# Routing the last three chunks inside the first twelve expert tiles, with split weights read back per tile

## The diff under test

The graph loop has no steps past its last chunk any more. Once 17 chunks have their destinations, VectorE makes a first table of 12 tiles that are already full. Their work starts after the last graph matmul, and the rest of the routing of chunks 17 to 19 is put between the steps of these tiles, on every engine; a second table lists the other 35. The weights are loaded, split and stored to DRAM (both parts) during the first two chunks, one or two experts at a time, by ScalarE and GpSimd. Each tile reads 512 KB of split first weights and 512 KB of split second weights from there into two buffers each. The affine of the third norm, once folded into the weights, is applied to each tile on VectorE. The tiles of the fixed start, 4 before, are 12.

```diff
+    EARLY = 12
+    KNOWN = LAST - 2
+    split_dram = nc.dram_tensor("split_weights", [E, P, 2, 2, H], F32, kind="Internal").ap()
...
+        PREP = [[(0, 0), (1, 1)], [(2, 0), (3, 1)], [(4, 0), (5, 1)], [(6, 1)], [(7, 1)]]
...
+        up_bank = [bank[0], ps_x, ps_g, bank[1]]
+        x_bank, y_bank, y_turn = ps_n3, ps_n2, ps_w
+        route_turn = ps_l[:, P:4 * P]
+        route_ranks = ps_l[:, 64:64 + 5 * E]
...
# SyncE, in the graph loop
+                    r = prepared(k.c, i, 2) if k.fixed else None
+                    if r is not None:
+                        sp.wait_ge(w_rest_ready, r + 1)
+                        for e, b in PREP[r]:
+                            sp.dma_start(split_dram[e, :, :, 0, :], w_high[b][:].bitcast(F32)).then_inc(w_stored, 16)
+                            sp.dma_start(split_dram[e, :, :, 1, :], w_rest[b][:].bitcast(F32)).then_inc(w_stored, 16)
...
+            def load_w(k, part, w, here):
+
+                e = sp.value_load(entry(early_e, tab_e, k), min_val=0, max_val=E - 1)
+                sp.dma_start(w[:, k.s, :, :].bitcast(F32).rearrange("p x h -> p (x h)"),
+                             split_dram[bass.ds(e, 1), :, part, :, :].rearrange("a p x h -> (a p) (x h)")
+                             ).then_inc(here[k.s], 16)
+
+            def load_tile(k):
+
+                b = k.back(1)
+                if not k.fixed or k.c < NT:
+                    load_x(k)
+                    free(sp, up_psum, (k.c - 1) * HC)
+                    load_w(k, 0, w1s, w1_here)
+                if not k.fixed or b.c >= 0:
+                    free(sp, y_psum, b.c - 1)
+                    load_w(b, 1, w2s, w2_here)
...
+            sp.wait_ge(early_ready, 1)
+            sp.wait_ge(adj_turned, CH * (2 * PIECES))
+            sp.wait_ge(w_stored, 32 * E)
+            for k in (At(KNOWN - 1, 0, KNOWN // 2), At(KNOWN - 2, 1, KNOWN // 2 - 1)):
+                sp.wait_ge(scattered[k.s], scatters(k))
+            chunks(sp, load_tile, EARLY + 2, 1, NT)
...
# GpSimd, after the graph loop
+            dest_there(K17)
+            dispatch(K17, K17.tiles()[0:1])
+            second_weight(K18)
+            dispatch(K17, K17.tiles()[1:2])
+            rstd(1, K19)
+            dispatch(K17, K17.tiles()[2:])
+            rstd(2, K19)
+            dest_there(K18)
+            dispatch(K18, K18.tiles())
...
# VectorE, the tiles
             def rows_in(k):
...
+                dve.tensor_scalar(x_full[:, k.s, :], x_bank[:], gbb[:, k.s, 0:1], gbb[:, k.s, 1:2], ALU.mult, ALU.add
+                                  ).then_inc(x_full_ready, 1)
...
             rows_in(At(0, 0, 0))
-            first_weights(At(1, 1, 0))
-            second_weights(At(0, 0, 0))
+            destinations(K17, ps_w)
+            route_top(K18)
+            residual(K19, route_turn)
+
+            def late_routing(n):
+
+                if n == 0:
+                    route_weights(K18)
+                    second_norm(K19)
+                if n == 1:
+                    destinations(K18, route_ranks)
+                if n == 3:
+                    dispatch_rows(K19)
+                    route_top(K19)
+                if n == 4:
+                    route_weights(K19)
+                if n == 5:
+                    destinations(K19, route_ranks)
+                if n == 6:
+                    late_table()
...
             def tile(k):
                 bb, nxt = k.back(2), k.back(-1)
                 rows_in(nxt)
-                first_weights(nxt.back(-1))
...
-                second_weights(nxt)
...
+                if k.fixed:
+                    late_routing(k.c)
+
+            chunks(dve, tile, EARLY, 2, NT)
```

More of the change, by code:

```diff
@@ L76, in graph_moe_kernel @@
     SKIP = LAST * U - START_LAST
+    EARLY = 12
+    KNOWN = LAST - 2
+    assert KNOWN * K * U - E * (U - 1) >= EARLY * U and EARLY % 2 == 0
     assert tuple(out.shape) == (N, D)
@@ new lines, in graph_moe_kernel @@
+        w_rest = [placed(f"w_rest{n}", [P, 2, H], at) for n, at in PREP_AT]
+        w_high = [placed(f"w_high{n}", [P, 2, H], at + 2 * H * 4) for n, at in PREP_AT]
+        PREP = [[(0, 0), (1, 1)], [(2, 0), (3, 1)], [(4, 0), (5, 1)], [(6, 1)], [(7, 1)]]
+        BY_HAND = [sum(len(r) for r in PREP[:n]) for n in range(len(PREP) + 1)]
+        assert gT_at + 4 * H * 4 <= rows_at and BY_HAND[-1] == E
+        x1_all = placed("x1_all", [P, HELD + 1, D], h_at, F32)
+        y_near = placed("y_near", [P, sum(FINAL[:3]), K, D], adjT_at, F32)
@@ L215, in graph_moe_kernel @@
+        y_far = placed("y_far", [P, sum(FINAL[3:]) + 1, K, D], nat_at, F32)
+        assert HELD <= KT and sum(FINAL[:3]) * K * D <= TS * KP * U and (sum(FINAL[3:]) + 1) * K * D <= NAT * HR * J
+        x1_parts = [x1_all[:, FROM[n]:FROM[n] + m, :] for n, m in enumerate(FINAL)]
         y_parts = [y_near[:, FROM[n]:FROM[n] + m, :, :] if n < 3 else y_far[:, FROM[n] - FROM[3]:FROM[n] - FROM[3] + m, :, :]
                    for n, m in enumerate(FINAL)]
-        x1_odd = x1_near[0:N - HELD * P, FROM[2], :]
+        x1_odd = x1_all[0:N - HELD * P, HELD, :]
@@ L275, in graph_moe_kernel @@
         cols_ready = sem("cols_ready")
+        col_ready = sem("col_ready")
+        early_ready = sem("early_ready")
+        w_loaded = sem("w_loaded")
+        w_high_ready = sem("w_high_ready")
+        w_rest_ready = sem("w_rest_ready")
+        w_stored = sem("w_stored")
+        w1_here = [sem(f"w1_here{s}") for s in range(2)]
+        w2_here = [sem(f"w2_here{s}") for s in range(2)]
+        x_full_ready = sem("x_full_ready")
         xs_loaded = [sem(f"xs_loaded{s}") for s in range(2)]
@@ L436, in scatters, with entry, prepared @@
             return (k.before * 4 + len(k.tiles())) * (K * 16)
+        def entry(early, late, k):
+            if k.fixed and k.c < EARLY:
+                return early[0:1, k.c:k.c + 1]
+            return late[0:1, k.c - EARLY:k.c - EARLY + 1] if k.fixed else late[0:1, bass.ds(k.c - EARLY, 1)]
+        def prepared(c, i, at):
+            n = c * PIECES + i - at
+            return n // 2 if n % 2 == 0 and 0 <= n // 2 < len(PREP) else None
+        K17, K18, K19 = At(LAST - 2, 1, 8), At(LAST - 1, 0, 9), At(LAST, 1, 9)
+        assert LAST == 19
         def fill_up(eng, experts):
@@ L465, in step @@
                 k2 = k.back(2)
[L466 to L472, removed]
                 for i in range(PIECES):
@@ L486, in step @@
                     if i == 2 and k2.there:
[L487 to L517, removed]
+                        keep_x1(k2)
@@ new lines, in keep_x1 @@
+            def keep_x1(k2):
+                sp.wait_ge(x1_ready, k2.c + 1)
+                o = k2.rows(x1_dram)
+                move_rows(sp, k2, lambda t, t0, m: o[t0 + (0 if t else SKIP):t0 + m, :],
+                          lambda t, t0, m: x1[(0 if t else SKIP):m, k2.s, t, :],
+                          (o.rearrange("(t p) d -> p t d", p=P) if not k2.last else None, x1[:, k2.s, :, :]),
+                          x1_stored[k2.s], 16)
+            chunks(sp, step, 6, 0)
+            keep_x1(K18)
@@ L518, in load_tile, with free, load_x @@
+            def free(eng, s, n):
+                if not isinstance(n, int) or n > 0:
+                    wait_alone(eng, s, n)
+            def load_x(k):
+                free(sp, xs_turned, k.c - 1)
+                free(sp, places_ready, k.c - 1)
+                start = sp.value_load(entry(early_row, tab_row, k), min_val=0, max_val=E * CAP)
                 sp.dma_start(xs[:, k.s, :, :], region_dram[bass.ds(start, U), :].rearrange("(t p) d -> p t d", p=P)
                              ).then_inc(xs_loaded[k.s], 16)
[L521 to L528, removed]
@@ new lines, in load_tile @@
+            def load_tile(k):
[7 more added lines that the diff above has]
+                    load_w(b, 1, w2s, w2_here)
+                if k.fixed and k.c == 2:
+                    keep_x1(K19)
+                if k.fixed and k.c == EARLY - 2:
+                    sp.wait_ge(masks_ready, 4)
+                    sp.dma_start(region_dram[E * CAP:E * CAP + U, :].rearrange("(t p) d -> p t d", p=P), fill
+                                 ).then_inc(filled, 16)
+                    sp.wait_ge(ends_ready, 1)
+                    fill_up(sp, range(E))
+                if k.fixed and k.c == EARLY - 1:
+                    for s in range(2):
+                        sp.wait_ge(scattered[s], scatters(At(CH - 2 + s, s, CH // 2 - 1)))
+                    sp.wait_ge(filled, 16 * (E + 1))
+                    sp.wait_ge(table_ready, 1)
@@ L566, in _, with relu, xn2_out @@
                                ).then_inc(h_high_ready, 1)
+            def relu(k1):
+                act.wait_ge(acc_done, k1.c + 1)
+                after(act, g_turned, k1.c)
+                act.activation(gT[:, 0:k1.n], acc[k1.s][:, 0:k1.n], ACT.Relu,
+                               bias=bu_col[:, 0:1]).then_inc(g_ready, 1)
+            def xn2_out(k2, turned):
+                act.wait_ge(xn2_turned, k2.c + 1)
```

(118 more changed lines are left out.)

340 lines of the change are left out of this document (163 added, 177 removed).

## What the kernel has to compute

```python
def reference(x, adj, item_feat, W_item, b_item, W_user, b_user,
              Wr, br, ln_g, ln_b, W1, b1, W2, b2):
    # x is 10000 x 128, adj is 10000 x 10000, all float32
    h = item_feat @ W_item.T + b_item
    b = layernorm(x) @ W_user.T + b_user
    x = x + relu(adj @ h + b)                          # graph part
    n = layernorm(x)
    top_p, top_idx = top_k(softmax(n @ Wr + br), 2)    # 2 of 8 experts
    weights = top_p / top_p.sum(-1, keepdims=True)
    xe = layernorm(n)[None] * ln_g[:, None] + ln_b[:, None]
    hid = gelu(einsum('end,edh->enh', xe, W1) + b1[:, None])    # 128 -> 512
    y = einsum('enh,ehd->end', hid, W2) + b2[:, None]           # 512 -> 128
    return x + sum over the two chosen experts of weights * y
```

## Baseline

| | us |
|---|---|
| median of 3 runs (lowest, highest) | 1809.58 (1800.19, 1811.41) |
| profiled execution, its own time | 1797.68 |
| its span | 1795.9 |
| TensorE busy | 1663.3 (93%) |
| VectorE busy | 1525.3 (85%) |
| GpSimd busy | 1228.4 (68%) |
| ScalarE busy | 600.0 (33%) |

### Profiler output for the unedited kernel

The page is one execution under the profiler, slowest core; times in us unless marked ns, Lnnn a source line. Parts: engine busy times, 40 slices in busy tenths (PEclk is TensorE's granted clock), DMA queues, the critical chain, the costliest instruction groups (busy, mean ns, idle before and its releaser), DMA issues.

```text
span 1795.9 us, 23813 instructions
## 1 busy us (share of the span) xinstructions
PE 1663.3 (93%) x6278; PEld 1056.1 (59%) x6278; DVE 1525.3 (85%) x2512; ACT 600.0 (33%) x549; POOL 1228.4 (68%) x1115
## 2 busy tenths in 40 slices
PE   1999999999999999999999999999997599999970
PEld 1755555555555555555555555555566478888850
DVE  0968898998998998998998998998997678888855
ACT  0422222222222222222222222222222288888850
POOL 0376668678678678678678678678677547777870
PEclk9999999999999999999999999999999599999995
DMA  9799999999999999999999999999977632222218
GB/s 224 211 326 322 331 304 340 305 316 346 298 323 351 299 318 347 315 311 335 321 312 334 326 311 334 324 312 328 325 241 213 160 108 82 82 82 81 82 58 348
DMA packets 346625, 479.90 MB, mean 267 GB/s; under 512 B 34040, under 2 KB 337744, under 8 KB 345808
## 3 DMA queue, kind: packets, MB, share of 16 engines
q1 hardware_dynamic: 198080, 247.04, 46.4%
q10 hardware_dynamic: 137424, 209.51, 36.2%
q0 software_dynamic: 11072, 22.76, 3.7%
HBM read 443.84 MB, written 35.37 MB: 267 GB/s over the span
## 4 chain that ended last, share of the span: by engine, by line
PE 43%; DVE 24%; issue 13%; POOL 13%; DMA 4%; ACTq 2%; SPq 1%; DVEq 0%; ACT 0%; POOLq 0%
PE bank L815 25%; DVE adjT L986 13%; POOL y_slots L767 10%; PE bank L828 4%; PE bank L823 4%; PE bank L825 4%; DVE xn L974 4%; DMA y_far<-y_slots 2%; POOL expert_regions L705 2%; DVE rows L1039 1%; DVE ln_stats L962 1%; ACTq L401 1%; PE bank L802 1%; POOL adj_rest L696 1%; PE bank L410 1%
## 5 line engine op out<-in xcount | busy, mean ns | idle before, releaser
L986 DVE STREAM_TRANSPOSE adjT<-nat 128x3328 f32<-128x3328 f32 x238 | 834.3, 3543 | 87.4 <-PE bank L828 87.4
L696 POOL TENSOR_TENSOR adj_rest<-adjT,adj_high 128x512 fp32r<-128x512 f32 (+1 forms) x600 | 732.8, 1254 | 214.2 <-ACT adj_high L590 214.1
L815 PE MATMUL bank<-adjT,h_rows 128*128 128x512 f32 (+1 forms) x1920 | 831.0, 586 | 1.8 <-DVE h_rows L957 1.8
L815 PEld LDWEIGHTS bank<-adjT,h_rows 128*128 128x128 f32 x1920 | 359.0, 190 | 414.7 <-issue 403.4
L590 ACT ACTIVATE adj_high<-adjT 128x2560 fp32r<-128x2560 f32 (+1 forms) x120 | 274.9, 2291 | 795.7 <-PE bank L828 795.7
L767 POOL DMA_INDIRECT y_slots<-spare,place_now x188 | 231.3, 1231 | 103.1 <-issue 65.0
L823 PE MATMUL bank<-adj_high,h_high 128*128 128x512 f32 (+1 forms) x600 | 278.7, 465 | 0.0
L828 PE MATMUL bank<-adj_rest,h_high 128*128 128x512 f32 (+1 forms) x600 | 234.1, 390 | 2.5 <-POOL adj_rest L696 1.4
L825 PE MATMUL bank<-adj_high,h_rest 128*128 128x512 f32 (+1 forms) x600 | 231.3, 386 | 0.0
L705 POOL DMA_INDIRECT expert_regions<-rows,dest x158 | 159.0, 1006 | 41.2 <-issue 39.9
L825 PEld LDWEIGHTS bank<-adj_high,h_rest 128*128 128x128 f32 x600 | 112.9, 188 | 46.5 <-issue 27.3
(11 more groups left out here) (151 smaller groups left out, 1462.6 us busy)
## 6 DMA issues: line engine op xcount, KB each, us to landing
nat<-in_adj SPq DMA_DIRECT2D x468, 416.0 KB, 7.9
nat<-in_adj ACTq DMA_DIRECT2D x468, 416.0 KB, 8.2
spare<-expert_regions SPq DMA_DIRECT2D x47, 260.0 KB, 2.9
y_near<-y_slots SPq DMA_DIRECT2D x3, 1792.0 KB, 10.2
xin<-in_x SPq DMA_DIRECT2D x19, 256.0 KB, 9.6
x_kept<-x SPq DMA_DIRECT2D x19, 256.0 KB, 10.6
y_slots<-spare,place_now POOLq DMA_INDIRECT x188, 2.3
h_rows<-in_L_gnn_item_feat ACTq DMA_DIRECT2D x4, 736.0 KB, 24.4
```

The lines of the kernel that those rows point to most:

```text
L696: pool.tensor_tensor(adj_rest[:, i % TS, WHOLE + j, 0:k.n], adjT[:, i % TS, WHOLE + j, 0:k.n], adj_high[:, j, 0:k.n].bitcast(F32), ALU.sub ...
L815: pe.matmul(acc[k.s][:, 0:k.n], h_rows[:, i * KP + j, :], adjT[:, i % TS, j, 0:k.n], start=(i == 0 and j == 0), stop=False)
L986: dve.transpose(adjT[:, i % TS, :, a * BLK:b * BLK].rearrange("p k (r a) -> p r k a", a=BLK), nat[:, s, 0:b - a, :].rearrange("p r (k j) - ...
```

## Measured

Run time went up by 5.4%.

The kernel became slower: 1906.12 us (median of 4 runs, 1903.86 to 1908.6) against 1809.82 us beside it, a ratio of 1.0539 with a 95% interval of 1.0514 to 1.0564. The profiled execution spans 1902.1 us, 106.2 us more than the 1795.9 us before.

The account below looks back on a forecast made before the run. The prediction took TensorE as full inside the tiles and without work for 48 us between the parts. Its terms, -44 + 12 (routing) + 10 (weight preparation) = -22 us, gave 1787 us, range 1763 to 1816 us.

Parts of the forecast that it names:

- The gain: Between graph and expert parts: first tile some 4 us after the last graph matmul, 48 us before, removing 44 us.
- The preparation: First chunks: preparing weights moves 12 MB (4 read, 8 written), 36 us of transfer time, 10 us of it reaching TensorE.
- The pace of the tiles: In the tiles: TensorE is full, so about 6.4 us a tile should stay; new affine priced at 0.69 us.
- The rival that the prediction named for a slower pace: In the tiles: 1 MB of weights per tile on one queue stretches the pace by 0.3 us, 14 us in all.
- The routing inside the tiles: In 12 tiles: some 30 us of routing against about 11 us free plus 9 us won; TensorE waits about 12 us.
- The way it could end slower: First chunks and tiles: 1809.6 - 44 + 12 + 36 + 14 = 1828 us; chance of slower by over 1%: 0.11.

## Review

### Why the prediction was wrong

**The outcome and its main cause.** The change cost 96 us (1906.1 against 1809.8 us) where 22 us were forecast to be won. The largest term is the preparation of the split weights in the first two chunks: it delayed the end of the graph part by 70.9 us (last graph matmul at 1453.1 us instead of 1382.2). 42.0 us of that are lost in the first chunk and 69.9 by the end of the third. About half is the serial round trip of load, high part, rest, store and next load, which takes 39.3 us for two experts and whose waits stand in the same in-order queues as the graph's own loads and rests. With the waits on these transfers taken out and as many bytes and as much split work kept (the later loads going from DRAM to DRAM), the graph part ended 34.7 us earlier and the kernel's ratio to the one before fell from 1.054 to 1.035. Most of the rest was found by two further steps: leaving out 10 MB of these transfers gave 17.3 us, leaving out the split work of six experts 7.8 us. The last 7.7 us were not tried apart; about 6 us are lost in the first chunk, where the first two experts are still prepared, 1 is won back on the way, and 3 are lost in the last chunk, which is longer by 2 to 3 us in every kernel with the change. These sum to 67.5 us; the missing 3.4 lie between the traces of kernels with the same preparation (1418.4 and 1415.0 us).

**The gain: right.** The prediction had the first tile start some 4 us after the last graph matmul and 44 us won. The hole of 48 us fell to 3.2 us, 44.8 us won.

**The preparation: the step that failed most.** The prediction priced 12 MB as 36 us of transfer time "of which I let 10 us reach TensorE, as the loads have a piece of lead". It counted bytes and looked at no wait: 10 us stood there for what measured 70.9 us, less some 2 us that the last chunk adds by itself. Of the bytes' price, 29 us for 10 MB at 340 GB/s, 17.3 us reached the graph's end. But the waits on them cost twice that, since each buffer had to be stored before it could be loaded again, and in the rounds of two experts the last transfer of a step landed 12 to 14 us after its issue, among the adjacency's loads. And the split work on ScalarE and GpSimd, which the prediction put at nothing, cost 7.8 us. The sign that this was waiting and not bandwidth was in the profile after: in 90 to 250 us the changed kernel moved 270 GB/s, less than the 325 GB/s before; with the waits out it moved 334 GB/s. While SyncE's or ScalarE's queue was empty behind such a wait, the other loaded the adjacency alone, at 208 to 209 GB/s, where both together moved 385. The Trainium skill, in "DMA: Bandwidth & Descriptors", section "Issuing engines are not separate DMA queues", says that transfers issued by different engines run on the same 16 DMA engines and interleave, and that a second issuing engine saves only the time of issuing. The trace agrees with the first, in that the packets of the two queues took 53.6% and 52.9% of the 16 engines' time in the same 4 us; it does not bear out the second, 209 against 385 GB/s. Why one queue alone moves less is not shown.

**The pace of the tiles: wrong.** The prediction said that the pace of about 6.4 us "should stay", since TensorE was full, and priced the affine as one more pass of 0.69 us on VectorE, with two copies gone. It went from 6.42 to 7.50 us, 35.6 us more over the last 33 tiles, though VectorE became less busy (about 67 of 100 us against 83.5 before). What counted was not the affine's length (0.81 us) but its place: ScalarE's high part of the next tile's rows now waited for VectorE, and stood in ScalarE's queue ahead of the hidden high part for which VectorE itself waits. That closes a ring of 7.3 to 7.7 us a tile through two engines that are busy for 67 and 72% of the time. With ScalarE taking the affine from PSUM itself the pace came back to 6.42 us and the kernel to 1864.7 us (a ratio of 1.034, from 1.054), with the same weights read per tile. The rival that the prediction named for a slower pace, 1 MB of weights per tile on one queue, thereby fell: TensorE was full at 245 GB/s.

**The routing inside the tiles: under-sized, and by the wrong model.** The prediction gave it 12 us, as what is left of some 30 us of routing when VectorE's free time of 11 us and 9 us won are taken off; these three give 10, not 12. The first 13 tiles took 45.5 us longer than before. 8.0 us of that went with the ring, and 10.7 us when the nine zero fills no longer stood in a row ahead of one tile's load. The remaining 28 to 30 us (112.6 to 115.2 us against 85.0) were not taken apart by a run. The windows of these 13 tiles, in the kernel before and in the one with ring, round trips, fills in a row and extra bytes taken out, show that VectorE's capacity is not what they are:

```profile
1429.40:1514.41 85.01, 80.64 (x385) 65.77 (x386) 64.89 (x121) 71.98 (x90) 44.63 (x36) 0.96 0.38 124
...
1400.06:1515.30 115.24, 93.23 (x425) 74.18 (x426) 78.07 (x234) 75.47 (x91) 75.13 (x66) 0.90 0.81 239
```

VectorE was busy 78.1 of 115.2 us, some 14 us more than 13 tiles take at its later pace (163.6 us for 33 tiles), not 30, and idle for 37. Of the 30.2 us, TensorE was idle for 17.6 more than before and busy for 12.6 more, at a granted clock of 0.90 where it had 0.96. So more than half of it is TensorE waiting, beside a VectorE that is a third idle; which of the routing's steps the waits come from is not shown. With the ring and the fills out, some 15 to 17 of the 45 us won between the parts were left; in the changed kernel as it stands, none.

**The way it could end slower**, 1828 us with all 36 us of transfers felt in the first chunks and a pace stretched by 1 MB of weights a tile on one queue, named the two places that cost most, but not the causes: in the first chunks the waits cost twice what the bytes did, and the pace did not hang on the queue. With the ring and the round trips out, the fills spread, and the extra bytes and the split work left out, the kernel took 1796.5 us, 0.46% under the one before (interval 0.27 to 0.66%). That last kernel stores the split weights of one expert where those of eight are needed, so no run here shows that a complete kernel of this arrangement gains.

### What to carry to other kernels

Before work is put into an in-order queue that feeds the bottleneck, write down the loop of its waits, with landing times as the trace shows them between the same neighbours, and compare its length with the period of the loop it joins: here a round trip of 39 us stood in every stretch of 22 us, and taking its waits out gave back 34.7 of the 70.9 us lost, with the bytes still moving. When an operation changes engines, look for the ring that it closes, not for its busy time: here a tile's pace was set by two engines that were idle for 28 and 33% of the time. Work that is moved out of a hole is paid again where it lands, and so is everything that the same queue had behind it, here nine small transfers ahead of one load.

### What the runs showed of the hardware

In the rounds of two experts the last of a step's transfers of weights landed after 12 to 14 us among the adjacency's loads, while a tile's 512 KB of first weights landed in a median of 4.4 us in the expert part. Loads of the adjacency from one queue alone moved 208 to 209 GB/s, from two queues together 385. The DMA engines were "busy" for a share of 1.08 at 209 GB/s and of 1.06 at 385 GB/s, so a share of over 1 does not tell that no more would fit. And where TensorE was held up in the first chunks, with 9.23 of 20 us busy, the granted clock of the stretch was 0.66 of full speed, a mixture of its two levels, 2.4 and 1.2 GHz, and the matmuls that were left ran slower too: those on the adjacency's rests took a mean of 610 ns there and 392 ns from 1000 to 1100 us, at full clock. With the waits out, the worst stretch of 20 us was 0.80.
